# Last attention started inside the ternary layer's last chunk; ternary up-products in three bf16 parts

**Profiler page.** How to read it: one execution, slowest core, us unless ns; L and a number is a source line. 1 busy time by engine, 2 the same in 40 slices (tenths; PEclk the granted TensorE clock), 3 DMA queues, 4 the chain that set the end, 5 groups by cost and what they waited for, 6 DMA issues and landing times.

```text
span 1773.4 us, 25371 instructions
## 1 busy us (share of the span) xinstructions
PE 1645.1 (93%) x9788; PEld 981.3 (55%) x9788; DVE 1038.8 (59%) x1863; ACT 767.8 (43%) x1757; POOL 407.4 (23%) x456
## 2 busy tenths in 40 slices
PE   7999879999999999999997888977999999979998
PEld 4666544433333334545563545764777777764556
DVE  4666577787787773433444853316777777842222
ACT  3421335667667776331111121116677777731111
POOL 2321000001010002200000057604555545630000
PEclk9998879999999999999998999988999999989999
DMA  5000220000000002010000030000000020000000
GB/s 175 2 8 13 60 73 2 1 2 1 1 1 2 1 1 101 0 49 0 1 1 15 1 119 1 1 6 1 7 1 7 1 81 1 1 1 0 12 12 24
DMA packets 28360, 34.95 MB, mean 20 GB/s; under 512 B 5713, under 2 KB 24722, under 8 KB 27730
## 3 DMA queue, kind: packets, MB, share of 16 engines
q1 hardware_dynamic: 28242, 33.35, 6.0%
HBM read 23.74 MB, written 2.10 MB: 15 GB/s over the span
## 4 chain that ended last, share of the span: by engine, by line
PE 80%; DVE 11%; POOL 3%; ACT 3%; issue 3%; DMA 0%; SPq 0%; POOLq 0%; DVEq 0%; ACTq 0%
PE PS L1157 8%; PE PS L1144 7%; PE PS L1116 6%; PE PS L1410 6%; PE PS L1416 6%; PE PS L2274 6%; PE PS L1431 5%; DVE arena L1325 3%; PE PS L2263 3%; PE PS L2241 3%; PE PS L1938 2%; PE PS L1921 2%; PE PS L339 2%; PE PS L2217 2%; PE PS L1193 2%
## 5 line engine op out<-in xcount | busy, mean ns | idle before, releaser
L1247 ACT ACTIVATE arena<-PS 128x512 f32<-128x512 f32 (+3 forms) x640 | 320.4, 535 | 175.3 <-PE PS L1144 77.4
L1325 DVE TENSOR_REDUCE arena<-PS 128x1 f32<-128x1024 f32 (+7 forms) x320 | 329.9, 1061 | 97.5 <-PE PS L1118 69.6
L1144 PE MATMUL PS<-arena 99*128 99x512 bf16 (+3 forms) x640 | 205.8, 353 | 1.4 <-ACT arena L1247 1.0
L1116 PE MATMUL PS<-arena 96*128 96x512 bf16 (+3 forms) x640 | 179.0, 358 | 18.3 <-DVE arena L1325 17.5
L190 POOL TENSOR_TENSOR rstd<-ve,mhalf 128x4 f32<-128x4 f32 x32 | 32.3, 1008 | 574.8 <-DVE ve L218 574.6
L185 ACT ACTIVATE XT<-PS 128x1024 f32<-128x1024 f32 x32 | 32.8, 1025 | 279.9 <-PE PS L178 279.9
L1157 PE MATMUL PS<-arena 128*32 128x512 f32 (+3 forms) x1280 | 150.5, 542 | 2.8 <-ACT arena L1253 1.7
L1144 PEld LDWEIGHTS PS<-arena 99*128 99x128 bf16 x640 | 60.6, 99 | 147.5 <-ACT arena L1247 115.9
L1410 PE MATMUL PS<-XT,arena 128*128 128x512 f32 x256 | 122.7, 602 | 4.8 <-DVE R L200 3.5
L2376 ACT ACTIVATE arena<-arena 128x128 f32<-128x128 f32 x256 | 123.4, 487 | 1.4 <-DVE arena L2553 1.4
L1416 PE MATMUL PS<-XT,arena 128*128 128x512 f32 x256 | 121.4, 597 | 0.0
(11 more groups left out here) (239 smaller groups left out, 2811.5 us busy)
## 6 DMA issues: line engine op xcount, KB each, us to landing
arena<-arena SPq DMA_DIRECT2D x55, 128.0 KB, 2.4
XT<-in_L_attn_xT SPq DMA_DIRECT2D x4, 512.0 KB, 6.6
X<-in_L_attn_x SPq DMA_DIRECT2D x4, 512.0 KB, 9.4
arena<-in_L_attn_out_w SPq DMA_DIRECT2D x1, 2048.0 KB, 7.8
out<-X SPq DMA_DIRECT2D x4, 512.0 KB, 2.9
arena<-in_dmask SPq DMA_DIRECT2D x1, 1024.0 KB, 5.8
arena<-in_L_ffn_W_up SPq DMA_DIRECT2D x1, 1024.0 KB, 5.3
arena<-in_L_ffn_W_gate SPq DMA_DIRECT2D x1, 1024.0 KB, 7.4
```

The lines of the kernel that those rows point to most:

```text
L1116: last = pe.matmul(flat[:, o:o + w], q, a.KS[0:SROWS, CH * kc:CH * kc + w], start=True, stop=kc < c)
L1144: last = pe.matmul(PS[:, b, lo:CH], a.KS[0:rows, P * j:P * (j + 1)], a.QS[0:rows, G1 * g + r, CH * c + lo:CH * (c + 1)], start=True, stop= ...
L1247: act.activation(a.PB[:, n % 3, r, lo:CH], PS[:, 4 + x % 3, lo:CH], ACT.Exp, scale=D0 ** -0.5).then_inc(a.e2, 1)
L1325: dve.tensor_reduce(dst, src, AX.X, ALU.max, negate=True).then_inc(a.m1, 1)
```

**Timings so far.**

| what | before |
|---|---|
| time, median of 3 (lowest, highest) | 1777.15 us (1771.39, 1779.97) |
| the profiled execution: time, span | 1775.2 us, 1773.4 us |
| TensorE, VectorE, ScalarE, GpSimd busy | 93%, 59%, 43%, 23% |
| granted TensorE clock, mean | 0.966 |
| ternary layer: first up-product, end of last residual sum | 1035.2, 1164.2 us |
| last attention: output weights start, first scores | 1172.0, 1215.7 us |
| TensorE busy and clock, 1189 to 1216 us | 16.4 of 27 us, 0.78 |
| TensorE busy and clock, 1216 to 1240 us | 19.2 of 24 us, 0.89 |

**Reference program.**

```python
# L2_attn: gated cumulative sum, plus a convolution of width 3 over the tokens (t_out)
u = x @ Wu.T + bu;  v = x @ Wv.T + bv
gates = sigmoid(relu(x @ Wg1.T + bg1) @ Wg2.T + bg2)
y = t_out + (cumsum(u * gates) * (v * gates)) @ Wu.T
# L2_ffn: the ternary layer
def ternary(w):            # groups of 64 weights
    scale = clip(mean(abs(bf16(w))), 1e-8)
    qs = clip(round(w / scale), -1, 1) * scale
    return w + (qs - w)    # straight-through form
h = square(relu(x @ ternary(W_fc).T))                 # 256 -> 1024
y = (h * rsqrt(mean(h * h) + eps)) @ ternary(W_proj).T   # 1024 -> 256
# L3_attn: 16 heads of 128, one key and value head, window of 64 tokens, a sink
q = rmsnorm(rope(x @ wq_comp @ wq_up)) * q_norm_w
k = rmsnorm(rope(x @ wk)) * k_norm_w;  v = x @ wv
p = softmax([q @ k.T / sqrt(128) where 0 <= i - j < 64, sink])[:-1]
y = ((p @ v) @ out_w1) @ out_w2                       # out_w1 in 4 groups
```

**Patch.** The up-products of the ternary layer take bf16 operands: the ternary weight is left as sign times scale in bf16 (the subtraction and addition of w are dropped for W_fc), and x is split into three bf16 parts, whose products are added in PSUM, part after part for each half of the inner dimension. The splitting is done by ScalarE (casts) and VectorE (two subtractions a chunk), for three chunks inside the gated layer before and for the rest in the ternary layer. Up-tiles of chunk c+1 alternate with half-tiles of the down-products of chunk c. ScalarE squares h and GpSimd only adds. Between the down-products of the last chunk stand the keys, compressed queries and first four projections of the last attention, and behind them half of its output weights and the first transposes; the other half is made around the first groups of the loop.

```diff
@@ -1727,9 +1727,16 @@
         if c >= 2:
             act.wait_ge(a.conv, c)
             tail_act(k, act, NC * 5 + c - 2, c - 2)
+            act.wait_ge(k.xt_done, NC * 4 + c - 1)
+            if c >= 3:
+                x_middle(k, act, c - 3)
+            x_high(k, act, c - 2)
     act.wait_ge(a.conv, NC)
     for c in (NC - 2, NC - 1):
         tail_act(k, act, NC * 5 + c, c)
+        act.wait_ge(k.xt_done, NC * 4 + c + 1)
+        x_middle(k, act, c - 1)
+        x_high(k, act, c)
...
@@ -1781,6 +1788,10 @@
         if c + 1 < NC:
             front(c + 1)
         tail_dve(k, dve, st, NC * 4 + c, c)
+        if c >= 2:
+            x_low(k, dve, c - 2)
+        if c >= 1:
+            x_residual(k, dve, c - 1)
 
...
+    a.acc = v(14 * n + 2048, [P, 2, CH])
+    a.rs = v(43450, [P, NT])
     a.g64 = v(14 * n + 2576, [P, P])
-    a.up = a.q[:, 0, :].rearrange("p (t e) -> p t e", t=KT)
+    a.up = a.wb[0].rearrange("p (t e) -> p t e", t=KT)
+    a.XP = v(0, [P, NC, 3, KT, CH], BF16)
...
+TERNARY_DVE = [(0, step, half) for step in range(3) for half in range(2)] + [(1, step, half) for step in range(5) for half in range(2)]
...
-        last = dve.tensor_tensor(q, q, sign, ALU.mult)
+        last = dve.tensor_tensor(sign if m == 0 else q, q, sign, ALU.mult)
     elif step == 3:
...
+def x_high(k, act, c):
+    a = k.l2f
+    act.activation(a.XP[:, c, 0, :, :], k.XT[:, :, CH * c:CH * (c + 1)], ACT.Copy).then_inc(a.x_cast, 1)
+
+
+def x_middle(k, act, c):
+    a = k.l2f
+    act.wait_ge(a.x_res, c + 1)
+    act.activation(a.XP[:, c, 1, :, :], a.xr, ACT.Copy).then_inc(a.x_cast, 1)
+
+
+def x_residual(k, dve, c):
+    a = k.l2f
+    dve.wait_ge(a.x_cast, X_HIGH[c])
+    if c >= 1:
+        dve.wait_ge(a.x_low, c)
+    dve.tensor_tensor(a.xr, k.XT[:, :, CH * c:CH * (c + 1)], a.XP[:, c, 0, :, :], ALU.subtract).then_inc(a.x_res, 1)
+
+
+def x_low(k, dve, c):
+    a = k.l2f
+    dve.wait_ge(a.x_cast, X_MIDDLE[c])
+    dve.wait_ge(a.x_res, c + 1)
+    dve.tensor_tensor(a.XP[:, c, 2, :, :], a.xr, a.XP[:, c, 1, :, :], ALU.subtract).then_inc(a.x_low, 1)
+
+
+X_HIGH, X_MIDDLE = (1, 3, 5, 7), (2, 4, 6, 8)
+
+
 def l2f_pe(k, pe):
     a, PS = k.l2f, k.PS
-    pe.wait_ge(a.part, 20)
-
-    def up(c):
-        pe.wait_ge(k.xt_done, NC * 4 + c + 1)
-        for it in range(HT):
-            n = HT * c + it
-            if n >= 2:
-                pe.wait_ge(a.r_s, n - 1)
-            for kt in range(KT):
-                last = pe.matmul(PS[:, n % 2, :], a.up[:, kt, P * it:P * (it + 1)], k.XT[:, kt, CH * c:CH * (c + 1)],
-                                 start=kt == 0, stop=kt == KT - 1)
-            last.then_inc(a.mm, 1)
-
-    def main(c):
-        if c + 1 < NC:
-            up(c + 1)
-        else:
-            pe.wait_ge(a.h_s, HT * NC)
-        pe.wait_ge(a.acc_s, c + 1)
+    pe.wait_ge(a.part, len(TERNARY_DVE))
+
+    def up(c, it):
+        n = HT * c + it
+        if it == 0:
+            pe.wait_ge(a.x_low, c + 1)
+        if n >= 2:
+            pe.wait_ge(a.r_s, n - 1)
+        for kt in range(KT):
+            for part in range(3):
+                last = pe.matmul(PS[:, n % 2, :], a.up[:, kt, P * it:P * (it + 1)], a.XP[:, c, part, kt, :],
+                                 start=(kt, part) == (0, 0), stop=(kt, part) == (KT - 1, 2))
+        last.then_inc(a.mm, 1)
+
+    def down(c, j, half):
+        for it in range(HT // 2 * half, HT // 2 * (half + 1)):
+            last = pe.matmul(f_tile(k, j), a.h[:, c % 2, it, P * j:P * (j + 1)], a.down[:, it, :],
+                             start=it == 0, stop=it == HT - 1)
+        if (j, half) == (TPC - 1, 1):
+            last.then_inc(k.f_ready, 1)
+
+    def squares(c):
+        pe.wait_ge(a.add_s, ADDS2 * (c + 1))
         if c >= 1:
             pe.wait_ge(a.ms, c)
         for j in range(TPC):
             last = pe.matmul(PS[:, 3, j:j + 1], a.acc[:, c % 2, P * j:P * (j + 1)], k.ones[:, 0:1], start=True, stop=True)
         last.then_inc(a.ssq, 1)
-        for j in range(TPC):
-            for it in range(HT):
-                last = pe.matmul(f_tile(k, j), a.h[:, c % 2, it, P * j:P * (j + 1)], a.down[:, it, :],
-                                 start=it == 0, stop=it == HT - 1)
-        return last
-
-    up(0)
-    chunks_pe(k, pe, 5, main)
+
+    for it in range(HT):
+        up(0, it)
+    for c in range(NC):
+        if c + 1 < NC:
+            up(c + 1, 0)
+            up(c + 1, 1)
+        pe.wait_ge(a.h_s, HT * (c + 1))
+        pe.wait_ge(k.r_done, NC * 5 + c)
+        for d in range(2 * TPC):
+            if d == (TPC if c + 1 < NC else 3):
+                squares(c)
+            down(c, d // 2, d % 2)
+            if c + 1 < NC and d + 2 < HT:
+                up(c + 1, d + 2)
+            if c + 1 == NC:
+                l3_front_pe(k, pe, d)
+        if 1 <= c < NC - 1:
+            tail_pe(k, pe, NC * 6 + c - 1, c - 1)
+
+
+ADDS2 = HT - 1
 
 
 def l2f_act(k, act, st):
     a = k.l2f
+
+    def square(c, it):
+        n = HT * c + it
+        act.wait_ge(a.h_s, n + 1)
+        if it == 0:
+            if c >= 2:
+                act.wait_ge(a.ssq, c - 1)
+            dst = a.acc[:, c % 2, :]
+        else:
+            if it >= 3:
+                act.wait_ge(a.add_s, ADDS2 * c + it - 2)
+            elif c >= 1:
+                act.wait_ge(a.add_s, ADDS2 * c + 1 - it)
+            dst = a.sq[:, it % 2, :]
+        act.activation(dst, a.h[:, c % 2, it, :], ACT.Square).then_inc(a.sq_s, 1)
+
     for c in range(NC):
         for it in range(HT):
             n = HT * c + it
@@ -1952,37 +2030,41 @@
             if n >= 2:
                 act.wait_ge(a.h_s, n - 1)
             act.activation(a.r[:, n % 2, :], k.PS[:, n % 2, :], ACT.Relu).then_inc(a.r_s, 1)
+            if it >= 1:
+                square(c, it - 1)
+        square(c, HT - 1)
+        if c == 0:
+            x_middle(k, act, NC - 1)
         if c >= 2:
             tail_act(k, act, NC * 6 + c - 2, c - 2)
-    for c in (NC - 2, NC - 1):
-        tail_act(k, act, NC * 6 + c, c)
+    l3_front_act(k, act)
 
 
 def l2f_pool(k, pool, st):
     a = k.l2f
 
     def squares(c):
-        if c >= 2:
-            pool.wait_ge(a.ssq, c - 1)
-        for it in range(HT):
-            pool.wait_ge(a.h_s, HT * c + it + 1)
-            h, acc = a.h[:, c % 2, it, :], a.acc[:, c % 2, :]
-            if it == 0:
-                last = pool.tensor_tensor(acc, h, h, ALU.mult)
-                st.link(last)
-            else:
-                st.link(pool.tensor_tensor(a.sq, h, h, ALU.mult))
-                st.link(pool.tensor_tensor(acc, acc, a.sq, ALU.add))
-        pool.tensor_scalar(a.sq[:, 0:1], a.sq[:, 0:1], 1.0, 0.0, ALU.mult, ALU.add).then_inc(a.acc_s, 1)
-        pool.wait_ge(a.acc_s, c + 1)
+        acc = a.acc[:, c % 2, :]
+        for it in range(1, HT):
+            pool.wait_ge(a.sq_s, HT * c + it + 1)
+            if ADDS2 * c + it >= 2:
+                pool.wait_ge(a.add_s, ADDS2 * c + it - 1)
+            pool.tensor_tensor(acc, acc, a.sq[:, it % 2, :], ALU.add).then_inc(a.add_s, 1)
+            if it == 5 and c >= 1:
+                root(c - 1)
+
+    def root(c):
+        pool.wait_ge(a.ms, c + 1)
+        rs = a.rs[:, TPC * c:TPC * (c + 1)]
+        pool.tensor_tensor(rs, rs, k.mhalf[:, 0:TPC], ALU.pow).then_inc(a.rms, 1)
 
     squares(0)
     for c in range(NC):
         if c + 1 < NC:
             squares(c + 1)
-        pool.wait_ge(a.ms, c + 1)
-        rs = a.rs[:, TPC * c:TPC * (c + 1)]
-        pool.tensor_tensor(rs, rs, k.mhalf[:, 0:TPC], ALU.pow).then_inc(a.rms, 1)
+        else:
+            root(c)
+            l3_front_pool(k, pool, st)
         tail_pool(k, pool, st, 5 * NC + c)
 
...
@@ -1995,17 +2077,28 @@
             dve.wait_ge(a.r_s, n + 1)
             if c >= 2 and it == 0:
                 dve.wait_ge(k.f_ready, NC * 5 + c - 1)
-                dve.wait_ge(a.acc_s, c - 1)
+                dve.wait_ge(a.sq_s, HT * (c - 1))
             r = a.r[:, n % 2, :]
             dve.tensor_tensor(a.h[:, c % 2, it, :], r, r, ALU.mult).then_inc(a.h_s, 1)
+            if it == 5 and c >= 1:
+                mean(c - 1)
+
+    def mean(c):
+        dve.wait_ge(a.ssq, c + 1)
+        dve.tensor_scalar(a.rs[:, TPC * c:TPC * (c + 1)], PS[:, 3, 0:TPC], 1.0 / HID, EPS_F32, ALU.mult, ALU.add)\
+           .then_inc(a.ms, 1)
 
     hidden(0)
+    x_low(k, dve, NC - 2)
+    x_residual(k, dve, NC - 1)
     for c in range(NC):
         if c + 1 < NC:
             hidden(c + 1)
-        dve.wait_ge(a.ssq, c + 1)
-        dve.tensor_scalar(a.rs[:, TPC * c:TPC * (c + 1)], PS[:, 3, 0:TPC], 1.0 / HID, EPS_F32, ALU.mult, ALU.add)\
-           .then_inc(a.ms, 1)
+        if c == 0:
+            x_low(k, dve, NC - 1)
+        if c + 1 == NC:
+            mean(c)
+            l3_front_dve(k, dve, st)
         dve.wait_ge(a.rms, c + 1)
...
+FRONT3 = {("kv", 0): 0, ("qc", 0): 2, ("project", 0, 0): 2, ("project", 0, 1): 0, ("project", 1, 0): 2, ("project", 1, 1): 0}
+
+
+def l3_banks(key):
```

(295 more changed lines are left out.)

158 lines of the change are left out of this document (73 added, 85 removed).

**Predicted.** Bound in turn by GpSimd in the ternary layer's first chunk, TensorE in later chunks, and waits and low clock at the last attention's start. 15 + 7.6 + 3 + 28 - 3 - 5 = 45 us saved: 1732 us, range 1717 to 1749.

**Outcome.** Change in run time: -2.5%.

The changed kernel takes 1730.2 us (median of four, 1727.84 to 1736.72), the kernel before, timed beside it, 1775.1 us: a ratio of 0.975, 95% interval 0.972 to 0.979, so about 45 us less. The profiled execution took 1727.84 us, with a span of 1726.0 us and a mean granted clock of 0.974 (before: 0.966).

What follows compares the result with a forecast made beforehand.

Steps and rivals of the forecast that it cites:

- 15 + 7.6 + 3 - 5, less 10 for the pieces moved in: Ternary layer: bf16 saves 15 us, removed idle 7.6, exposed sums 3; splitting x costs 5, prologue work moved in about 10.
- 53.1 - 15 - 3: Last attention's start: 53.1 us from last residual sum to first scores becomes 15; deferred output weights cost 3.
- 15 us less TensorE work: Ternary layer's up-products: a block takes 10.3 us in bf16 instead of 14.00 in f32, so four save 15 us.
- a loss of 5 us for splitting x: Gated layer before: subtractions added to VectorE's chain, and copies ahead of the first Relu, cost 5 us.
- squares on ScalarE, adds alone on GpSimd and interleaved blocks remove 7.6 us: Ternary layer: these three changes remove 7.6 us of TensorE idle, and two exposed sums, 3 us.
- the 7.6 + 3 forecast: Ternary layer: 7.6 us of idle removed, plus 3 us for two exposed residual sums.
- 53.1 less 25 saves 28: Last attention's start: about 10 us of work moves into the last chunk, 15 us stay behind its down-products; saves 28.
- The other half of the output weights costs 3 us in the first groups: First score groups of the last attention: 8 us of output weights meet about 5 us of idle, a loss of 3.
- The case for slower: Last chunk: TensorE stalls at each new wait and splitting delays the gated layer over 10 us: about 1788 us, chance 0.02.

**Why the forecast time was right, and which of its steps were not.**

**The main cause.** The start of the last attention no longer waits where it waited. The change's 42.2 us, between fixed points of the program from the gated layer to the steady loop of the last attention (299.32 us before, 257.15 after), lie for 28.6 us behind the start of the ternary layer's last chunk and for 13.6 us ahead of it. In the part behind, TensorE does the same products, in 92.9 us before and 64.3 after: it is idle for 19.2 us less, and its products take 9.4 us less at a granted clock of 1.00 instead of 0.85. Taken back step by step, each kernel built on the one below it, the gain falls apart so (us; the last chunk's part is cleaner, as the kernels between share the code ahead of it, and their traces still differ by up to 1.3 us there):

| step | whole stretch | its share | of it from the last chunk on | median time |
|---|---|---|---|---|
| kernel before | 299.3 | | | 1771.9 to 1775.1 |
| new ternary layer (bf16 parts, interleaved), old start of the attention | 283.9 | 15.4 | 1.8 | 1757.3 |
| order of output weights, keys and queries | 281.4 | 2.5 | 3.8 | 1753.3 |
| keys, compressed queries and projections in PSUM banks 0 to 3, not 6 and 7 | 271.3 | 10.1 | 8.8 | 1745.1 |
| half of the output weights around the first groups | 270.0 | 1.3 | 2.4 | 1742.8 |
| start ahead of the last chunk's layer norm, not behind it | 258.7 | 11.3 | 10.3 | 1732.4 |
| its pieces among the last down-products, not behind them | 257.2 | 1.5 | 1.4 | 1730.2 |

Two steps make 19 of the 28.6 us: not waiting for the last chunk's x (10.3 us), and more banks for the pieces (8.8 us). The place that the change gives the pieces, inside the last chunk's down-products, is worth 1.4 us by itself. The medians say the same (10.4, 8.2 and 2.2 us), though they come from different chips, and steps of 1 to 4 us are within the spread of their runs. The shares hold for this order of taking back; another order could give others.

**The time.** 1732 us was forecast and 1730.2 us came. The sum was right in part because its misses cancel, and that is luck: up to the last down-product of the ternary layer 10.6 us were forecast (15 + 7.6 + 3 - 5, less 10 for the pieces moved in) and 2.5 measured, behind it 35 forecast (53.1 - 15 - 3) and 39.7 measured. The stretch became 42 us shorter, 3 less than the forecast's sum; the medians differ by 45, the last 3 us of it outside the stretch or noise.

**bf16 parts, "15 us less TensorE work": the work was right, its worth was not.** A hidden tile takes 1.29 us in bf16 against 1.75 in f32, and where nothing else limits a chunk it is 3.4 us shorter. The Trainium skill ("TensorE: Matmul & The Clock Gate", section "Wait — 56ns, not 53.3ns?") gives 215.7 ns for a bf16 product 512 columns wide at full clock; this trace agrees, with 1.29 us for six.

**The step that failed, "a loss of 5 us for splitting x".** With f32 up-products and no splitting the kernel took 1732.6 us, so all of bf16 brought 2.4 us in the median, within the spread, and 3.9 us in the stretch: 11 of the 15 us were given back, not 5. 1.9 us are the longer gated layer. 8.7 were lost up to the end of the ternary layer's second block of down-products, nearly all in its first chunk. There the Relus of the next chunk stood behind a cast on ScalarE that waited for two subtractions of VectorE, which took 2.29 and 2.10 us and stood behind a whole chunk of squares; TensorE stopped for 4.0 us. The forecast counted the added operations, and not where they stand in each engine's program order. With these operations moved one chunk later the kernel took 1723.2 us, 7.0 less, and the stretch 5.5 less. Most of the rest lies in the first ten hidden tiles: from the layer's transposes to the first down-product it was 17.7 us, against 19.8 with f32, 2.1 saved where ten tiles at 0.46 give 4.6. The granted clock was 0.77 over the first 8.3 us of these products, and from 1041 us on TensorE waited 0.7 us behind VectorE's squares. Four of those took 1.6 us each, with a bf16 tile every 1.29 us and GpSimd's adds running beside them; in the f32 kernel, with a tile every 1.72 us, adds and squares hardly overlap, and the squares took 0.69.

**GpSimd's idle, "squares on ScalarE, adds alone on GpSimd and interleaved blocks remove 7.6 us": removed, but by the order alone.** With GpSimd squaring and adding again the kernel took 1729.4 us, no more than the changed one, and TensorE waited 0.77 us where it had waited 6.52. GpSimd needs some 20 us a chunk; blocks that alternate leave it 25 and ask for its sum in the middle of the down-products. No run kept the old order with the squares moved. The terms' size was right too: with the new order and f32 products, the layer up to its last chunk took 102.6 us instead of 112.2, 9.6 less against the 7.6 + 3 forecast.

**"53.1 less 25 saves 28" at the start: right in direction, too small, and for a reason that was only partly named.** The first scores came 9.9 us behind the last down-product, not 15; the pieces ran at full clock (16 records of output weights in 3.47 us, where 64 took 16.50 before, a pace of 4.13). The forecast spoke of waits and a low clock in general. It didn't see that the projections wait for each other's banks: put back into two banks they cost 1.27 us of idle each time, then half the clock, 8.2 us in the median. Nor did it part the cover of the layer norm, 10.3 us, from the place among the down-products, 1.4.

**"The other half of the output weights costs 3 us in the first groups": the number was right, the reason half so.** From the first scores (1215.64 and 1165.37 us) to the steady loop (1238.39 and 1191.60) it went from 22.7 to 26.2 us, 3.5 more. The forecast had the weights' 8 us fill 5 us of idle. TensorE's idle time there fell only from 4.8 to 3.2 us, and its busy time rose by 5.1, less than the weights' 7.7, as the granted clock rose from 0.88 to 1.00. Against making them ahead of the scores, deferring gains 1.3 to 2.4 us.

**The case for slower**, a TensorE that stalls at each new wait in the last chunk, didn't come: in the last chunk, 1127.5 to 1155.5 us, it is busy 26.9 of 28.0 us.

What stays open: the banks' 8.8 us are 6.5 of idle time and 2.3 of slower products, and the layer norm's 10.3 are 6.9 and 3.4, but no run parts the low clock from the waits that go with it. Of the 13.6 us ahead of the last chunk, 9.6 are the order and 3.9 the bf16 parts net of the splitting; what each piece of the new order is worth wasn't measured.

**What to carry to other kernels.**

When a layer starts by tokens of the first chunk, look for what keeps it behind the last chunk's norm, and for the banks its first pieces share: here these two were worth 10.3 and 8.8 us, while the finest interleaving on top of them gave 1.4. When an operation is added to an engine "with time to spare", follow the program order behind it: the next instruction of that engine may be what TensorE's banks wait for, and moving the addition past it can pay more than the faster product: here 5.5 us, against 3.9 us net for bf16. A saving and its cost may lie in different chunks; compare the chunks one by one.
